# Attention by query groups, with the output projection and the normalised rows beside the scores, and weight casts by columns

## The chip, the cores and the metric

The kernel runs on all 8 cores of one Trainium2 chip, each with one sequence of 2048 tokens of width 1024 and no communication between them. The metric is the device time in microseconds of the slowest core, from the first instruction to the last. The profile shows one execution on the slowest core, core 3.

## The reference

Each core computes, for its 2048 x 1024 input x:

```python
x = x + 0.5 * ffn(layernorm(x))
x = x + attention(layernorm(x))       # one head of 128, causal, 2048 tokens
x = x + 0.5 * ffn(layernorm(x))

def attention(h):
    q, k, v = h @ wq, h @ wk, h @ wv
    s = where(causal, q @ k.T / sqrt(128), -inf)
    return (softmax(s) @ v) @ wo

def ffn(h):   # 32 experts of inner width 512, top 4 of 2 groups out of 4
    idx, w = route(h)                 # sigmoid of h @ router.T
    mixed = sum_k w[k] * down[idx[k]](silu(gate[idx[k]](h)) * up[idx[k]](h))
    return mixed + shared_down(silu(shared_gate(h)) * shared_up(h))
```

Both FFNs use the same weights.

## The kernel before

Every engine has a program written out by hand, and semaphores are the only order between engines. The tokens are 16 tiles of 128. The stages of a core, with their times in the profile, are: first LayerNorm and router (to 54 us), shared experts (to 270), the first expert pass of 96 slots of 128 tokens, three for each expert (to 1010), the merge of the expert outputs with the second LayerNorm and the projections q, k, v (to 1150), the attention (to 1221), output projection with the third LayerNorm and router (to 1293), the shared experts again (to 1484), the second expert pass (to 2163), and the last merge with the store of y.

**Weights.** `wall` holds the expert weights in float32: 128 rows of 12288 for each expert, gate and up in the first 8192 columns, down in the last 4096. POOL loads them with DMAs that cast to bfloat16 (`pool_sp_gu`, line 1221, and `pool_sp_dn`, line 1226). The down weights are also cast once, from DRAM to DRAM, into `wcache` in bfloat16 (`pool_convert`, line 1217), one DMA of 1024 KB written for each expert. Experts 20 to 31 are cast in the first shared stage (`EARLY = 20`), experts 0 to 19 in the middle: 8 of them right after the merge, 12 when row 13 of the third LayerNorm has been written. In the first pass experts under `EARLY` load their down weights from `wall` in float32, the others from `wcache`; in the second pass all load from `wcache`, issued by SyncE (`sp_down_rows`, line 1360), which first waits for all casts (line 1346). POOL's queue is in order: shared weights, casts, then the loads of the first experts and the gathers of token rows.

**Merge** (`dve_merge`, line 986). For each tile SyncE loads four rows of `pout_d` per token, and VectorE adds them with four instructions of 1024 columns. ScalarE makes the statistics (`act_stats`), VectorE the scale, ScalarE the normalised row (line 1078), TensorE 8 transposes (line 249), and ScalarE copies them to `xfm` (line 1085). After every four tiles TensorE projects q, k, v (`pe_proj`, lines 430 and 439) and ScalarE casts them (line 1133).

**Maxima** (`pe_at_max`, line 453; VectorE line 993). When all projections are there, TensorE computes for each of the 16 tiles all causal scores in one of two banks of 2048 columns, and VectorE reduces them to the negated row maximum. Split in a high and low part, transposed and spread (`mshift`), it enters the scores as one more matmul.

**Scores** (`pe_at_score`, `pe_at_ctx`, `act_attention`). Four groups of 512 queries; in group G there are 4G + 4 key tiles, 40 steps in all. A step is: scores of one key tile by 512 queries and the shift (lines 467, 469, a mask at line 472 on the diagonal), ScalarE's exp (line 1142), and two steps later the context (line 482) and, with a matrix of ones, the row sums spread over all partitions (line 484). At a group's end VectorE takes the reciprocal of 512 sums (line 1015) and scales the context (line 1017).

**Output and rows.** For each tile TensorE makes the output projection in two halves (`pe_at_out`, line 501), VectorE adds them (line 1024) and makes the statistics (lines 561 to 566), ScalarE the root (line 1061), VectorE the scale (lines 571, 574), ScalarE the normalised row, SyncE stores it to `xln_d` (line 1324) for the later gathers, TensorE transposes it, ScalarE copies it, and TensorE multiplies with the router (line 258). The rows have three buffers here.

In the shared stage (lines 299, 311, 329) VectorE also runs the routing, step by step, up to `rowi` at line 866, and SyncE spills seven tiles of x to `xs_d` (line 1331) to make room for weights.

## Time and profile before

| | us |
|---|---|
| median of 3 runs | 2307.51 (2306.34 to 2310.05) |
| profiled execution | 2301.97 |
| span of core 3 in it | 2300.4 |
| spans of the 8 cores | 2267.3 to 2300.4 |
| busy: TensorE, VectorE, ScalarE, POOL | 1767.3, 867.5, 565.5, 598.8 |
| DMA | 458.29 MB, mean 199 GB/s |

The busy times are sums over the whole span, and the stages have different limits, so a stage's own windows are to be read: the busy time of each engine, the granted TensorE clock (1.00 is 2.4 GHz), the DMA engines' busy share and what they moved, in GB/s written. In the timeline a row gives start, length, engine, line, operation, output and input, and in brackets how long the engine had been idle and what released it. "x8" means eight instructions merged in one row. The chain that ended last lies on DMA for 39% and on TensorE for 49% of the span.

### The profile page before, as it was taken

The page shows a single profiled execution, that of the slowest core. Times are in us where ns is not written, and L with a number is a line of the kernel's source. Part 1 is how long each engine was busy: PE and PEld are TensorE (multiplying, and loading weights), DVE is VectorE, ACT ScalarE, POOL GpSimd, SP SyncE. Part 2 cuts the span into 40 slices and gives each one's busy share as a digit, 9 for nine tenths or more (in the row PEclk, how much of TensorE's full clock was granted, in tenths as well). Part 3 has the DMA queues.
Part 4 walks back from the last instruction along what each step waited for, and adds up shares of the span by engine and source line. Part 5 has one row for each costly group of instructions (what it writes and reads, how often), then busy time and mean ns, then how long its engine had stood idle before and what let it go on. Part 6 is the DMA issues. An engine that isn't in the chain of part 4 may idle for free.

```text
span 2300.4 us, 30035 instructions; the slowest of 8 cores (2267.3 to 2300.4 us)
## 1 busy us (share of the span) xinstructions
PE 1767.3 (77%) x9739; PEld 862.9 (38%) x9739; DVE 867.5 (38%) x1497; ACT 565.5 (25%) x910; POOL 598.8 (26%) x666
## 2 busy tenths in 40 slices
PE   4999979887788998842575799989888888988400
PEld 3444334443344444421222444444444444444200
DVE  5565212222222222227556666322222222222266
ACT  6100012222122222226724400122222222222100
POOL 2000134333333444310100100144444344343100
PEclk9888778898898999975686799999999999999755
DMA  9999789999999999859897798789999999998398
GB/s 254 152 136 130 139 182 195 198 194 197 198 197 214 231 221 223 224 141 322 230 130 104 113 135 129 176 207 210 226 234 220 230 226 229 213 223 222 129 329 304
DMA packets 119205, 458.29 MB, mean 199 GB/s; under 512 B 44549, under 2 KB 44677, under 8 KB 97554
## 3 DMA queue, kind: packets, MB, share of 16 engines
q0 software_dynamic: 82704, 303.28, 72.0%
q1 hardware_dynamic: 34178, 144.71, 18.5%
q10 hardware_dynamic: 2176, 8.39, 1.1%
q8 instruction: 86, 1.41, 0.2%
q14 instruction: 61, 0.50, 0.1%
HBM read 1389.49 MB, written 158.33 MB: 673 GB/s over the span
## 4 chain that ended last, share of the span: by engine, by line
PE 49%; DMA 39%; DVE 7%; issue 3%; ACT 1%; ACTq 0%; POOL 0%; DVEq 0%; SPq 0%; POOLq 0%
DMA wT<-wall,idxwi 18%; PE pa L403 10%; PE pa L414 9%; PE pb L383 9%; DMA wT<-pout_d 7%; DMA x_sb<-wall,idxwi 5%; DMA xfm<-wall,idxwi 5%; PE pa L299 5%; PE pb L329 5%; PE pa L311 5%; DVE x_sb L986 3%; PE pb L353 2%; DMA x_sb<-x 1%; PE pb L362 1%; DMA wT<-wsh 1%
## 5 line engine op out<-in xcount | busy, mean ns | idle before, releaser
L955 DVE COPY hfm<-pb 128x512 bf16<-128x512 bf16 x192 | 81.5, 425 | 813.4 <-PE pb L362 813.4
L403 PE MATMUL pa<-wT,xgT 128*128 128x512 bf16 x912 | 250.3, 424 | 105.2 <-DMA wT<-wall,idxwi 103.1
L1124 ACT ACTIVATE sG<-pa 128x512 bf16<-128x512 f32 x192 | 114.7, 597 | 522.9 <-PE pa L403 522.9
L414 PE MATMUL pa<-wT,xgT 128*128 128x512 bf16 x912 | 220.8, 386 | 0.0
L383 PE MATMUL pb<-wT,hfm 128*128 128x512 bf16 x912 | 218.8, 383 | 0.0
L970 DVE TENSOR_TENSOR sG<-pa,sG 128x512 bf16<-128x512 f32 x192 | 132.8, 692 | 221.6 <-PE pa L414 221.6
L986 DVE SCALAR_TENSOR_TENSOR x_sb<-wT,w4a,x_sb 128x1024 f32<-128x1024 f32 x128 | 164.4, 1284 | 97.4 <-DMA wT<-pout_d 86.9
L403 PEld LDWEIGHTS pa<-wT,xgT 128*128 128x128 bf16 x912 | 93.6, 105 | 241.4 <-issue 163.1
L1114 ACT COPY spool<-pb 128x512 f32<-128x512 f32 x156 | 91.4, 586 | 238.4 <-PE pb L383 238.4
L1114 ACT COPY xfm<-pb 128x512 f32<-128x512 f32 x152 | 89.1, 586 | 235.9 <-PE pb L383 235.9
L947 DVE COPY xgT<-pb 128x1024 bf16<-128x1024 bf16 x192 | 132.7, 691 | 27.1 <-PE pb L353 17.6
L299 PE MATMUL pa<-xfm,wT 128*128 128x512 bf16 x512 | 136.2, 414 | 2.6 <-DMA wT<-wsh 2.6
L1210 POOL DMA_INDIRECT xln<-xln_d,rowi x78 | 80.2, 1028 | 213.2 <-PE pb L353 108.4
L311 PE MATMUL pa<-xfm,wT 128*128 128x512 bf16 x512 | 134.0, 409 | 0.0
L383 PEld LDWEIGHTS pb<-wT,hfm 128*128 128x128 bf16 x912 | 90.0, 99 | 110.2 <-issue 11.1
L329 PE MATMUL pb<-wT,hfm 128*128 128x512 bf16 x512 | 124.9, 408 | 7.4 <-DVE x_sb L920 5.1
L403 PE MATMUL pa<-xfm,xgT 128*128 128x512 bf16 x336 | 92.8, 426 | 49.1 <-DMA xfm<-wall,idxwi 49.1
L1210 POOL DMA_INDIRECT hfm<-xln_d,rowi x76 | 78.3, 1030 | 160.1 <-PE pb L353 105.6
L414 PEld LDWEIGHTS pa<-wT,xgT 128*128 128x128 bf16 x912 | 86.0, 100 | 83.9 <-issue 11.1
L1232 POOL DMA_INDIRECT wT<-wall,idxwi x76 | 76.6, 1007 | 156.9 <-ACT spool L1114 93.2
L1102 ACT ACTIVATE sG<-pa 128x512 bf16<-128x512 f32 x64 | 38.2, 597 | 320.7 <-PE pa L299 320.7
L249 PE MATMUL pb<-ident,xln 128*128 128x128 bf16 x208 | 25.1, 296 | 113.1 <-ACT xln L1078 113.1
(233 smaller groups left out, 2381.3 us busy)
## 6 DMA issues: line engine op xcount, KB each, us to landing
wT<-wall POOLq DMA_DIRECT2D x38, 2048.0 KB, 22.3
wT<-pout_d SPq DMA_DIRECT2D x22, 2048.0 KB, 16.8
wcache<-wall POOLq DMA_DIRECT2D x32, 1024.0 KB, 80.5
xfm<-wall POOLq DMA_DIRECT2D x14, 2048.0 KB
wT<-wcache SPq DMA_DIRECT2D x26, 1024.0 KB, 13.7
x_sb<-wall POOLq DMA_DIRECT2D x12, 2048.0 KB
wT<-pout_d SPq DMA_DIRECT2D x20, 1024.0 KB, 14.4
wT<-wall POOLq DMA_DIRECT2D x12, 1024.0 KB, 24.0
```

Of the source, the lines that this page charges most:

```text
L299: i_ = te.matmul(gps[:, 0:NTW], wT[:, 512 * kk + 128 * c:512 * kk + 128 * (c + 1)], xfm[:, T * kk + NTW * nt:T * kk + NTW * (nt + 1)], sta ...
L311: i_ = te.matmul(ups[:, 0:NTW], wT[:, o:o + 128], xfm[:, T * kk + NTW * nt:T * kk + NTW * (nt + 1)], start=(kk == 0), stop=(kk == KC - 1))
L329: i_ = te.matmul(pD[gi % 2][:, 0:512], hfm[:, NTW * ac + 128 * s_:NTW * ac + 128 * (s_ + 1)], wT_sb[2 * (ac // 4)][:, o:o + 512], start=(a ...
L383: i_ = te.matmul(pD[h2][:, 0:512], hT[k % 2][:, 128 * c:128 * (c + 1)], wL[b][:, o:o + 512], start=(c == 0), stop=(c == IC - 1))
L403: i_ = te.matmul(pGU[k % 2][:, 0:512], xT[:, 128 * kk:128 * (kk + 1)], wL[b][:, 512 * kk:512 * (kk + 1)], start=(kk == 0), stop=(kk == KC ...
L414: i_ = te.matmul(pGU[2 + k % 2][:, 0:512], xT[:, 128 * kk:128 * (kk + 1)], wL[b][:, 4096 + 512 * kk:4096 + 512 * (kk + 1)], start=(kk == 0 ...
L947: v.tensor_copy(out=xgT[:, 1024 * (k % 2):1024 * (k % 2 + 1)], in_=pT[:, 0:1024]).then_inc(S["sp_xt"], 1)
L970: v.tensor_mul(out=hb[q], in0=pGU[2 + q][:, 0:512], in1=sG[:, 512 * q:512 * (q + 1)]).then_inc(S["sp_mul"], 1)
L986: v.scalar_tensor_tensor(out=xt, in0=mgk[b][k], scalar=w4a[:, M:M + 1], in1=xt, op0=ALU.mult, op1=ALU.add).then_inc(S["mg_acc"], 1)
L1114: s.copy(out=mixsc[q][:, 512 * h2:512 * (h2 + 1)], in_=pD[h2][:, 0:512]).then_inc(S["sp_ev"], 1)
L1124: s.activation(out=sG[:, 512 * q:512 * (q + 1)], in_=pGU[q][:, 0:512], func=AF.Silu).then_inc(S["sp_act"], 1)
L1210: g.indirect_dma_start(out=xg[b], out_offset=None, in_=xln_d, in_offset=IndirectOffsetOnAxis(rowi[:, j:j + 1], 0), bounds_check=bound["tok ...
```

## The change

- **Casts.** `EARLY` is 22: ten experts (22 to 31) are cast early, 22 in the middle, all 22 issued at once after the shared weights. Each cast is four DMAs of 1024 columns.
- **Maxima.** Groups 0 to 2 are done beside the merge: scores in banks of 512 columns, one reduce for each bank, and a small reduce over a group's parts. Only group 3 (tiles 12 to 15) is left after the last projection.
- **Scores.** The row sums are matmuls with the exps as weights and 4 columns of `sel4`, so that they come out one per partition. There are three score banks instead of four and one context bank instead of two. ScalarE copies the context unscaled.
- **Output and rows.** The output projection of a group's tiles, transposes of normalised rows and the rows themselves stand at fixed steps of the score loop (tables `OUT_AT`, `ROOT_AT`, `NORM_AT`, `TR_AT`). VectorE's add multiplies by the reciprocal of the sum. ScalarE takes one root for four tiles. Rows have eight buffers. VectorE copies the transposes of tiles 0 to 7 and 12 to 15, ScalarE those of 8 to 11.

```diff
-EARLY = 20
+EARLY = 22
...
+    def pe_at_max(te, a):
+        te.wait_ge(S["at_pc"], 3 * (a + 1))
+        for p in range(ATP[a], ATP[a + 1]):
+            qi, b = ATM[p]
+            w = min(512, 128 * (qi + 1) - 512 * b)
+            ps = pD[p % 2]
+            if p >= 2:
+                te.wait_ge(S["at_m"], p - 1)
+            i_ = te.matmul(ps[:, 0:w], qfm[:, 128 * qi:128 * (qi + 1)],
+                           kfm[:, 512 * b:512 * b + w], start=True, stop=(b < a))
...
-        ps = pGU[n % 4][:, n0:512]
-        if n >= 4:
-            te.wait_ge(S["at_e"], n - 3)
+        ps = pGU[n % 3][:, n0:512]
+        if n >= 3:
+            te.wait_ge(S["at_e"], n - 2)
...
-        if j == 0 and G >= 2:
-            te.wait_ge(S["at_n"], G - 1)
-        te.matmul(pCtx[G % 2][:, n0:512], vtm[:, 128 * j:128 * (j + 1)],
+        if j == 0 and G >= 1:
+            te.wait_ge(S["at_n"], G)
+            te.wait_ge(S["at_rv"], G)
+        te.matmul(pD0[:, n0:512], vtm[:, 128 * j:128 * (j + 1)],
...
-        te.matmul(pSum[G % 2][:, n0:512], ones128[:, :], atr[n % 8][:, n0:512],
-                  start=(j == 0), stop=(j == 4 * G + 3)).then_inc(S["at_c"], 1)
+        for q in range(n0 // 128, 4):
+            i_ = te.matmul(pSm, atr[n % 8][:, 128 * q:128 * (q + 1)],
+                           sel4[:, 4 * q:4 * q + 4], start=(j == 0 and q == 0),
+                           stop=(j == 4 * G + 3 and q == 3))
+        i_.then_inc(S["at_c"], 1)
...
     def pe_attention(te):
-        pe_at_max(te)
+        pe_at_last_max(te)
         for n in range(len(ATB) + 2):
             if n < len(ATB):
                 pe_at_score(te, n)
             if n >= 2:
                 pe_at_ctx(te, n - 2)
-        te.wait_ge(S["at_n"], 4)
+            pe_at_slots(te, n)
+        for i in range(4):
+            pe_at_out(te, 12 + i)
+            pe_rows_tr(te, 8 + i)
+            if i == 1:
+                te.wait_ge(S["at_rv"], 4)
+            if i >= 1:
+                pe_routing(te, 1, 2 * i - 2)
+                pe_routing(te, 1, 2 * i - 1)
+        for i in range(4):
+            pe_rows_tr(te, 12 + i)
+            pe_routing(te, 1, 6 + 2 * i)
+            pe_routing(te, 1, 7 + 2 * i)
...
+    def dve_merge_ln(v, dv):
+        for t in range(TT + 1):
+            if t < TT:
                 dve_merge(v, 0, t)
             if t >= 1:
+                dve_scale(v, dv, 1, t - 1)
+            if t in (8, 12, 16):
+                dve_at_max(v, dv, t // 4 - 2)
...
+            v.wait_ge(S["at_o"], t + 1)
+            v.scalar_tensor_tensor(out=xt, in0=pO, scalar=rinv[:, t:t + 1], in1=xt,
+                                   op0=ALU.mult, op1=ALU.add).then_inc(S["at_oc"], 1)
+            v.wait_ge(S["at_oc"], t + 1)
+            dve_stats(v, dv, t)
+            if t % 4 == 0 and t >= 4:
+                dve_scale_group(v, dv, a - 1)
+            if 4 <= t < 12:
+                dve_rows_copy(v, t - 4)
...
     def act_attention(s):
...
+            for a in range(4):
+                if n == ATC[a] + 1:
+                    act_at_ctx(s, a)
+            for a in range(2):
+                if ROOT_AT[a] == n:
+                    act_rows_root(s, a)
+            for t in range(8):
+                if NORM_AT[t] == n:
+                    act_rows(s, t)
...
     def pool_convert(g, lo, hi):
         for e in range(lo, hi):
-            g.dma_start(out=wcache[128 * e:128 * (e + 1), :],
-                        in_=wall[128 * e:128 * (e + 1), 8192:12288]).then_inc(S["w_cv"], 16)
+            for c in range(4):
+                g.dma_start(out=wcache[128 * e:128 * (e + 1), 1024 * c:1024 * (c + 1)],
+                            in_=wall[128 * e:128 * (e + 1), 8192 + 1024 * c:
+                                     8192 + 1024 * (c + 1)]).then_inc(S["w_cv"], 16)
...
-            pool_convert(g, 0, 8)
-            g.wait_ge(S["ln_x"], 3 * TT - 2)
-            pool_convert(g, 8, EARLY)
+            pool_convert(g, 0, EARLY)
...
+    OUT_AT = [6, 8, 10, 12, 15, 18, 21, 24, 27, 31, 35, 39]
+    ROOT_AT = [15, 27]
+    NORM_AT = [16, 17, 19, 20, 28, 29, 31, 32]
+    TR_AT = [18, 20, 22, 24, 30, 32, 34, 36]
```

Three places show how the order moves. The first is TensorE at the end of the merge, in the changed kernel, from the transposes of tile 14 to the last maxima (line 252 transposes, 456 and 459 maxima of the groups, 433 and 442 projections, 472 the last maxima):

```order
L252 MATMUL pb<-ident,xg 128x128 x8
L456 MATMUL pb<-wT 128x512 x2
L456 MATMUL pb<-wT 128x128
L459 MATMUL pb<-maskq,ident 128x128
L456 MATMUL pb<-wT 128x512 x2
...
L456 MATMUL pb<-wT 128x512 x3
L459 MATMUL pb<-maskq,ident 128x128
L252 MATMUL pb<-ident,xln 128x128 x8
L433 MATMUL pa<-xfm,wT 128x512 x16
L442 MATMUL pa<-wT,xfm 128x128 x32
L472 MATMUL pa<-wT 128x512 x3
```

Before, the transposes of tile 15 followed those of tile 14 directly; now the twelve pieces of group 2 stand between them. On VectorE the same pieces (line 1049) come after the last scale (lines 600 and 603):

```order
L600 RECIPROCAL rstd<-rstd 128x1
L603 SCALAR_TENSOR_TENSOR nmrs<-nm,rstd 128x1
L1049 TENSOR_REDUCE mxp<-pb 128x1 x12
L1053 TENSOR_REDUCE mxn<-mxp 128x4
L1059 TENSOR_TENSOR hfm<-ident 32x16
L1063 TENSOR_REDUCE mxn<-pa 128x1
L1063 TENSOR_REDUCE mxn<-pb 128x1
```

Sixteen reduces stood there before; now a block of twelve short ones and four long ones, with the last projection between the two. The third place is ScalarE in the scores of group 2, from step 14 (line 1223 exps, 1232 the root of four tiles, 1242 rows):

```order
L1223 ACTIVATE spool<-pa 128x512 x2
L1232 ACTIVATE rstd<-lnt 128x4
L1223 ACTIVATE spool<-pa 128x512
L1242 ACTIVATE xln<-x_sb,nmrs,rstd 128x1024
L1223 ACTIVATE spool<-pa 128x512
L1242 ACTIVATE xln<-x_sb,nmrs,rstd 128x1024
L1223 ACTIVATE spool<-pa 128x512 x2
L1242 ACTIVATE xg<-x_sb,nmrs,rstd 128x1024
```

Before, exps alone stood there, and root and rows came after the last of them; now a root and four rows stand between five exps.

## Rows read from the trace of the kernel before

**Rows 1.** Windows by stage of core 3, the columns in the first line
```profile
core 3: us, PE busy (x) PEld busy (x) DVE busy (x) ACT busy (x) POOL busy (x), PEclk, DMA share, GB/s
220.00:300.00 80.00, 73.20 (x298) 31.25 (x299) 20.30 (x39) 8.31 (x14) 16.01 (x19) 0.79 0.77 140
270.00:1010.00 740.00, 626.42 (x3456) 308.54 (x3456) 174.05 (x289) 169.75 (x288) 285.50 (x301) 0.90 0.93 196
1010.00:1131.00 121.00, 28.23 (x211) 18.47 (x212) 85.69 (x94) 72.14 (x110) 2.28 (x3) 0.56 0.93 291
1175.00:1221.00 46.00, 45.51 (x176) 13.61 (x175) 12.15 (x6) 22.40 (x41) 0.00 (x0) 0.82 1.01 112
1221.00:1293.00 72.00, 34.51 (x290) 19.81 (x291) 54.66 (x130) 38.76 (x50) 6.14 (x12) 0.53 0.54 103
1245.00:1285.00 40.00, 21.40 (x187) 12.64 (x188) 32.70 (x83) 25.30 (x32) 0.35 (x1) 0.50 0.19 69
1293.00:1484.00 191.00, 177.62 (x873) 82.28 (x872) 116.29 (x253) 22.05 (x35) 6.61 (x8) 0.99 0.88 137
```

**Rows 2.** Timeline, POOL's issues of gate and up loads in the first pass: start, length
```profile
447.27 0.58 POOL L1221 DMA_DIRECT2D wT<-wall  x1 [0.32 <-issue]
...
744.58 0.58 POOL L1221 DMA_DIRECT2D x_sb<-wall  x1 [0.30 <-issue]
...
926.13 0.57 POOL L1221 DMA_DIRECT2D xfm<-wall  x1 [0.17 <-issue]
```

**Rows 3.** Timeline, VectorE in the first merge
```profile
1100.43 5.45 DVE L986 SCALAR_TENSOR_TENSOR x_sb<-wT,w4a,x_sb 128x1024 f32<-128x1024 f32 x4 [1.17 <-DMA wT<-pout_d]
...
1119.31 5.45 DVE L986 SCALAR_TENSOR_TENSOR x_sb<-wT,w4a,x_sb 128x1024 f32<-128x1024 f32 x4 [1.46 <-DMA wT<-pout_d]
```

**Rows 4.** Timeline, VectorE, the last scale and the maxima
```profile
1133.97 0.16 DVE L574 SCALAR_TENSOR_TENSOR nmrs<-nm,rstd 128x1 f32<-128x1 f32 x1
1150.46 0.29 DVE L993 TENSOR_REDUCE mxn<-pa 128x1 f32<-128x128 f32 x1 [16.33 <-PE pa L455]
...
1151.86 0.68 DVE L993 TENSOR_REDUCE mxn<-pb 128x1 f32<-128x512 f32 x1
...
1162.46 1.88 DVE L993 TENSOR_REDUCE mxn<-pa 128x1 f32<-128x1664 f32 x1
...
1168.25 2.28 DVE L993 TENSOR_REDUCE mxn<-pb 128x1 f32<-128x2048 f32 x1
```

**Rows 5.** Timeline, ScalarE in the scores
```profile
1176.04 1.28 ACT L1142 ACT_TABLE_LOAD   x1 [26.11 <-PE pa L472]
...
1213.06 0.60 ACT L1142 ACTIVATE spool<-pa 128x512 bf16<-128x512 f32 x1 [0.47 <-PE pa L469]
...
1214.13 0.60 ACT L1142 ACTIVATE spool<-pa 128x512 bf16<-128x512 f32 x1 [0.47 <-PE pa L469]
```

**Rows 6.** Timeline, TensorE's transposes of one tile, twice
```profile
1138.99 0.61 PE L249 MATMUL pb<-ident,xln 128*128 128x128 bf16 x8 [1.62 <-ACT xln L1078]
...
1258.57 1.01 PE L249 MATMUL pb<-ident,xln 128*128 128x128 bf16 x8 [1.56 <-ACT xln L1078]
```

**Rows 7.** Timeline, a tile of the output stage; last line, the chain of waits
```profile
1256.82 1.28 DVE L1024 TENSOR_TENSOR x_sb<-x_sb,pb 128x512 f32<-128x512 f32 x2
1257.08 1.24 ACT L1078 ACTIVATE xln<-x_sb,nmrs,rstd 128x1024 bf16<-128x1024 f32 x1 [0.29 <-DVE nmrs L574]
...
1260.46 1.29 DVE L1024 TENSOR_TENSOR x_sb<-x_sb,pb 128x512 f32<-128x512 f32 x2
...
1234.59 11.62 DMA xln_d<-xln
```

**Rows 8.** Timeline, casts on POOL and the first cached load on SyncE
```profile
1284.65 6.14 POOL L1217 DMA_DIRECT2D wcache<-wall  x12 [147.26 <-ACT xln L1078]
...
1410.67 0.32 SPq L1360 DMA_DIRECT2D x_sb<-wcache  x1
```

**Rows 9.** The page's costliest groups, VectorE's copy of 1024 columns
```profile
L947 DVE COPY xgT<-pb 128x1024 bf16<-128x1024 bf16 x192 | 132.7, 691 | 27.1 <-PE pb L353 17.6
```

More of the change, by code:

```diff
@@ L999, in dve_attention @@
                                op=ALU.subtract))
-        dv(v.tensor_tensor(out=diag2, in0=ident[0:32, 0:TT], in1=ident[0:32, TT:2 * TT],
-                           op=ALU.add))
         v.wait_ge(dv.sem, k)
@@ new lines, in act_rows_copy @@
+    def act_rows_copy(s, t):
+        s.wait_ge(S["ln_tr"], 2 * TT + t + 1)
+        s.copy(out=xfm3[:, :, 128 * t:128 * (t + 1)],
+               in_=pXb[:, 0:KC * 128].rearrange("p (c t) -> p c t", c=KC)).then_inc(
+                   S["ln_cp"], 1)
+    def act_attention(s):
+        for n in range(len(ATB) + 2):
+            if n < len(ATB):
+                act_at_exp(s, n)
+            for a in range(4):
[4 more added lines that the diff above has]
+                    act_rows_root(s, a)
+            for t in range(8):
+                if NORM_AT[t] == n:
+                    act_rows(s, t)
+        act_rows_root(s, 2)
+        act_rows(s, 8)
+        for t in range(9, 12):
+            act_rows(s, t)
+            act_rows_copy(s, t - 1)
+        act_rows_copy(s, 11)
+        act_rows_root(s, 3)
+        for t in range(12, TT):
+            act_rows(s, t)
```

290 lines of the change are left out of this document (172 added, 118 removed).

## The prediction

> **What bounds the kernel now.** I read the windows by stage first, then the issue times of the expert loads, then the timeline of VectorE, ScalarE and TensorE through the attention block. In the two expert passes the DMA engines are the limit: their share is 0.93 over the first pass and they move 196 GB/s [rows 1]. The cover differs by kind of load. Gate and up loads of experts whose down weights come in float32 follow each other every (744.58 - 447.27) / 12 = 24.8 us, those with down weights from the cache every (926.13 - 744.58) / 9 = 20.2 us [rows 2]. Between the passes no engine is a limit: from 1221 to 1293 TensorE is busy for 34.5 of 72 us at a granted clock of 0.53, about its lower level of 1.2 GHz, and VectorE for 54.7 [rows 1]. That stretch is a chain over tiles: VectorE needs 1260.46 - 1256.82 = 3.64 us a tile (two adds of 512, two statistics, the small ones), ScalarE, the transposes and the router follow it, and one row store of 11.62 us stood in the chain too [rows 7]. The casts are the DMA engines' work there: from 1175 to 1221 they write 112 GB/s at a share of 1.01, all of it casts, and from 1245 to 1285 the share is 0.19, since the second batch is only issued at 1284.65 [rows 1, 8].
>
> **The change, part by part.** Times are those of the profiled core 3.
>
> *Ten early casts, not twelve.* Two casts leave the start. Nothing waits for them: from 220 to 300 the share is 0.77 and TensorE is busy for 73.2 of 80 us [rows 1], so I take 0 (ends: 0, and -19, which is two casts of 1.05 MB at 112 GB/s if they were all on the path). Experts 20 and 21 now load their down weights in float32 in a pass that DMA bounds: 2 x (24.8 - 20.2) = **+9** (ends 0 and +12).
>
> *Maxima of groups 0 to 2 beside the merge.* VectorE gets 24 reduces of at most 512 instead of 12 long ones. One of 512 takes 0.68 us [rows 4]. Group 0 (about 2.5 us) comes after tile 8, group 1 (8 reduces, about 5.4) after tile 12. VectorE's idle time behind them is 1.17 and 1.46 us [rows 3], so the merge ends about 7.9 - 2.6 = 5 us later. Group 2 (12 reduces, 8.2 us plus waits, say 9.2) stands after the last scale, which ended at 1134.13 [rows 4]. On TensorE it stands ahead of the transposes of tile 15, and so of the last projection, with two banks in turn: what was free time of VectorE is now waited for. Those transposes began at 1138.99, 4.9 us behind that scale [rows 6]; now 9.2 behind it. With the 5.3 of the merge the projection and the first reduce after it come 5.3 + 9.2 - 4.9 = 9.6 later, at 1160.1. Ahead of it stand four scores instead of one, 0.8 more, and the last four reduces take from 1162.46 to 1170.53, 8.1 us [rows 4]. So the maxima end at 1169, not 1170.5: **-2**, where the 12 short rows that left the block (1150.46 to 1162.46) suggest -12. Ends: -11, with the group-2 reduces hidden, and +5.
>
> *Scores with more beside them.* Before: 46 us (1175 to 1221 [rows 1]), with 1.07 us a step of four matmuls of 512, the pitch of the exps [rows 5], so 0.27 each. Added on TensorE: 24 output matmuls x 0.27 = 6.5; 8 groups of transposes at about 0.75 (0.61 and 1.01 in [rows 6]) = 6; the single context bank waits at three group ends for ScalarE's copy, 3 x 0.6 = 2. The row sums become 136 matmuls of 4 columns with a weight load each in place of 40 of up to 512: -2. ScalarE gets, beside its exps of 0.60 [rows 5], eight rows of 1.24 [rows 7], three copies of 0.6, and twice a square root with a table load of 1.28 before and another after it [rows 5]. In steps 15 to 20 that is 6 x 0.6 + 4 x 1.24 + 2 x 1.28 + 0.2, plus some 2.4 of waiting for the group's scale, which VectorE makes only after the statistics of tile 4: 13.7 us beside TensorE's 9.5. Three score banks hide about 1.3, so TensorE loses 3 us in each of the two groups, 6 in all. Queued behind ScalarE's wait are the exps, and behind them the context matmuls. Sum **+18** (ends +6, where ScalarE never falls behind, and +32). VectorE's 12 tiles of 3.5 us and 8 copies of 0.7 fit into 62 us.
>
> The Trainium skill (ScalarE: Activation LUTs, What ACT_TABLE_LOAD costs) gives 1.28 us for the load and 1.38 us more for a drain at each switch of function set. By it the four switches in the scores would cost 5.5 us more, this term would be +23.5 and the sum -9.5. The load's length agrees with the trace [rows 5]; there the engine had been idle before it, so no drain shows.
>
> *The tail.* Before, 72 us from the last sum to the first shared matmul (1221 to 1293 [rows 1]). Now four tiles are left. Counted from the last context matmul: copy 0.8, output and its start 0.9, four tiles of VectorE. Tile 13's output stands behind the transposes of row 8, which wait for the root of group 2, so the first tile's round is 7.9 us and the others 3.5: the last statistics end near 19.8. Root and scale 0.9, first row 1.3; then transposes (0.8, with their start 1.0) and VectorE's copy (0.7 [rows 9]) share one PSUM bank, 4 x 1.75 = 7; the last two tiles' router 1. That makes 30. The reciprocals of 512 columns and the 11.6 us store go with it (eight row buffers instead of three). **-42** (ends -48 and -34).
>
> *Casts.* All 22 are issued at once, 88 DMAs of 1024 columns. POOL's issuing, half a microsecond each as in [rows 8], is covered by POOL's idle time. In order: shared weights until about 1175, 22 x 9.4 = 206 us of casts, row stores (4.2 MB) and spills (3.7 MB) some 26: end near 1410, about where the wait for all casts ends now (1410.67) [rows 8]. The expert pass would begin at 1293 - 2 + 18 - 42 + 191 = 1458 (191 us of shared experts at a clock of 0.99 [rows 1]). In between 6.8 MB for the first experts need 35 us at 196 GB/s: 13 us to spare, but the first loads queue behind each other where the engines were idle before, **+2** (ends 0 and +10). The cover of all this is idle DMA time; were it gone, each later microsecond of casts would be one of the kernel.
>
> Sum: +9 - 2 + 18 - 42 + 2 = **-15**. The profiled execution took 2301.97 us at a span of 2300.4; the median of the runs is 2307.51, 5.5 above it. I forecast 2307.5 - 15 = **2292.5**.
>
> **The rivals.**
> *The queue of casts sets the second pass (slower).* A piece of a row is now 4 KB read and 2 KB written, and a DMA writes 256 KB, not 1 MB. For it: the engines are at 1.01 while casts run [rows 1], so any cost per piece adds time. Against: loads of pout_d, whose rows are 4 KB, move 291 GB/s from 1010 to 1131 at a share of 0.93 [rows 1], so pieces of 4 KB as such are not slow. If pieces make the casts x% slower, 2.1 us come for each per cent, 13 us are spare, and 15 + 5 more must be eaten: above 16% the kernel is slower than before. At 20%: 41 - 13 = 28, so 2320.5. Its place is the wait of SyncE for all casts and then TensorE's first waits in the second pass. The Trainium skill (DMA: Bandwidth & Descriptors, Bandwidth) asks for DMAs of 1 MiB or more for 75% of peak; no run here shows the smaller size in a full queue. Chance 0.16.
> *ScalarE bounds the scores.* If it falls behind twice as far as I reckon (switches of function that cost more than the load, a later scale), TensorE loses 14 us instead of 6 and the sum is -7: 2300.5. For: ScalarE's 13.7 against 9.5 above; against: ScalarE is busy for only 22.4 of 46 us now [rows 1]. Chance 0.20.
> *A denser block runs at the higher clock.* The clock granted from 1221 to 1293 is 0.53 and in the scores 0.82 [rows 1], although it is 0.99 once TensorE is busy all the time. If it is near 1.0 in the block, half-speed steps at its head and transposes and projection at its end save some 12 us: 2280. Against: the tail still waits for VectorE. Chance 0.15.
> *The overlap does not come about*, the outputs waiting until scores end, since each needs VectorE's add of the one before: then +18 would stay small and the tail long, near 2303. The slots are two to four steps apart, 2.7 to 5 us, against VectorE's 3.5 us, so only group 0 is tight. I count it into ScalarE's case.
>
> **How the numbers follow.** My forecast has 0.49, the three rivals 0.16, 0.20, 0.15. Within 0.2%, 4.6 us, counts as the same: about what a measurement of this kernel can tell from no change. Faster: all of 0.49 and 0.15 and 0.14 of ScalarE's case: 0.78. Same: 0.05 of that case and 0.02 of the casts': 0.07. Slower: 0.15. The range takes in the clock's case (2280) with some of its spread, 2275, and ScalarE's with a later merge or a late first load, 2310; it leaves out most of the casts' case.
>
> **What would show it.** Right: expert loads 20 and 21 at a 24.8 us pitch; the last reduce near 1169 + 9; scores of 60 to 66 us; 30 us from the last context matmul to the shared experts; SyncE's first cached down load less than 20 us ahead of the pass, and shares near 1 without the hole. Wrong: gaps of TensorE before context matmuls above 10 us in sum (ScalarE); casts under 100 GB/s and TensorE waiting for weights at the start of the second pass (casts); a shared stage at a lower clock than 0.99, which I have not counted.

## The result and the profile after

The changed kernel takes 2303.67 us (median of 21 runs, 2297.03 to 2360.59), the kernel before on the same chip 2312.03 (21 runs). The ratio is 0.9961, 95% interval 0.9946 to 0.9977: 9 us faster. On a second chip it was 0.9947 (0.9928 to 0.9967), 12 us. Of each kernel the comparisons leave out the executions in which one half of the chip ran at a lower clock. The profiled execution took 2297.16 us; its slowest core is core 7, with a span of 2295.6 us.

The stages of core 7 answer to [rows 1]: merge, projections and maxima, scores, tail, shared experts.

```profile
core 7: us, PE busy (x) PEld busy (x) DVE busy (x) ACT busy (x) POOL busy (x), PEclk, DMA share, GB/s
1025.00:1140.00 115.00, 36.88 (x235) 21.18 (x236) 90.99 (x106) 71.56 (x109) 0.00 (x0) 0.56 0.86 280
1140.00:1180.00 40.00, 22.06 (x144) 10.93 (x141) 19.91 (x28) 11.29 (x17) 38.37 (x76) 0.74 0.91 135
1180.00:1257.00 77.00, 64.47 (x359) 24.75 (x360) 37.99 (x71) 37.86 (x58) 8.80 (x18) 0.66 1.11 126
1257.00:1289.00 32.00, 14.74 (x206) 11.08 (x205) 18.68 (x35) 15.70 (x17) 0.00 (x0) 0.55 1.01 127
1289.00:1479.00 190.00, 177.38 (x872) 82.09 (x870) 116.19 (x253) 22.19 (x35) 6.42 (x8) 0.99 0.95 151
```

The tail went from 72 to 32 us, as forecast, and the DMA engines' hole of 0.19 is gone. The scores went from 46 to 77 us, at a granted clock of 0.66 instead of 0.82. TensorE's waits in them were 2.8 + 0.4 us on core 7 before; now:

```profile
PE pb L502 <- DVE rinv L1093: 5.5, 2, 3.4
PE pb L523 <- DVE xfm L1083: 4.9, 3, 3.1
PE pa L486 <- DVE sG L1076: 2.8, 1, 2.8
```

Each line gives the sum, the number of waits and the longest; the third, 2.8 us for the shifts, stood there before. The second is TensorE's transposes waiting for VectorE's copy of the tile before, which empties their one bank. The first line is new in kind. A group's first context matmul waits for the reciprocal of the last group's sums (0.18 us), since both use one bank, and the reciprocal stands on VectorE behind an output tile of 3.2 us:

```profile
1201.29 0.39 PE L488 MATMUL pa<-sG,ones 32*128 32x512 bf16 x1
...
1201.59 1.28 DVE L1097 SCALAR_TENSOR_TENSOR x_sb<-pb,rinv,x_sb 128x1024 f32<-128x1024 f32 x1
...
1204.69 0.15 DVE L595 TENSOR_SCALAR lnt<-mv 128x1 f32<-128x1 f32 x1
1204.79 0.18 DVE L1093 RECIPROCAL rinv<-pa 128x4 f32<-128x4 f32 x1
...
1205.12 0.58 PE L502 MATMUL pb<-spool,wT 128*128 128x512 bf16 x1 [3.45 <-DVE rinv L1093]
...
1205.65 0.59 PE L486 MATMUL pa<-wT 128*128 128x512 bf16 x1
```

Before the wait a matmul of 512 columns takes 0.39 us in this view, after it 0.59: the granted clock goes from 0.87 (1200 to 1205) to 0.50, and is back only after 1220:

```profile
1200.00:1205.00 5.00, 1.67 (x8) 0.45 (x6) 4.45 (x10) 1.57 (x3) 0.00 (x0) 0.87 1.02 83
1205.00:1210.00 5.00, 4.88 (x22) 1.46 (x22) 1.52 (x2) 2.72 (x4) 0.00 (x0) 0.50 1.23 113
...
1215.00:1220.00 5.00, 5.00 (x27) 2.12 (x27) 4.12 (x7) 3.96 (x6) 0.00 (x0) 0.50 1.11 108
1220.00:1225.00 5.00, 4.22 (x37) 2.02 (x35) 3.45 (x6) 1.75 (x4) 0.00 (x0) 0.92 1.21 145
```

The tail (core 7) ran as forecast. The last statistics end at 1278.1 us, 20.8 after the last context matmul (forecast 19.8), and the last four tiles' transposes and VectorE's copies, which share one bank, follow each other every 1.95 us (forecast 1.75):

```profile
1277.94 0.15 DVE L595 TENSOR_SCALAR lnt<-mv 128x1 f32<-128x1 f32 x1
...
1283.71 0.69 DVE L1083 COPY xfm<-pb 128x1024 bf16<-128x1024 bf16 x1 [1.26 <-PE pb L523]
1285.66 0.69 DVE L1083 COPY xfm<-pb 128x1024 bf16<-128x1024 bf16 x1 [1.26 <-PE pb L523]
```

In the merge VectorE was busy for 91 of 115 us. The reduces of a group's maxima are short, but TensorE feeds them through two banks with gaps (those of group 1, where the granted clock was 0.50 from 1117 to 1125 us):

```profile
1117.86 0.89 DVE L1049 TENSOR_REDUCE mxp<-pb 128x1 f32<-128x512 f32 x2 [1.45 <-PE pb L456]
1119.39 1.02 DVE L1049 TENSOR_REDUCE mxp<-pb 128x1 f32<-128x512 f32 x2 [0.64 <-PE pb L456]
1120.92 1.16 DVE L1049 TENSOR_REDUCE mxp<-pb 128x1 f32<-128x512 f32 x2 [0.51 <-PE pb L456]
1122.44 1.29 DVE L1049 TENSOR_REDUCE mxp<-pb 128x1 f32<-128x512 f32 x2 [0.37 <-PE pb L456]
```

Single executions differ by several microseconds in the expert passes, and by more between chips. So terms are read from means over the eight cores, kernel against kernel on one chip. "Front" is from the last merge instruction to the first score, the tail from the last context matmul to the shared experts. Both kernels on the second chip:

| us, mean of 8 cores | before | changed | difference | forecast |
|---|---|---|---|---|
| first expert pass | 775.4 | 768.8 | -6.6 | +9 |
| merge, then front | 103.8 + 44.7 | 113.0 + 40.6 | +9.2 - 4.1 | -2 |
| scores | 45.7 | 76.6 | +30.9 | +18 |
| tail | 71.2 | 31.7 | -39.5 | -42 |
| shared experts, entry of the second pass | 191.5 | 190.7 | -0.8 | +2 |
| the rest | | | -0.6 | 0 |
| sum | | | -11.5 | -15 |

The sum is near, but only the tail was sized well: a first pass 16 us better than forecast hid a merge 7 and scores 13 us worse.

### The profile page after: what moved, and what is told of

It is laid out like the page before. It is cut to its first block, busy times and chain, and to the rows that moved or that the text cites. A ratio compares the mean times of both kernels' runs of the same rounds, so it can differ in the third digit from the quotient of the medians.

```text
span 2295.6 us, 30230 instructions; the slowest of 8 cores (2272.2 to 2295.6 us)
## 1 busy us (share of the span) xinstructions
PE 1727.5 (75%) x9835; PEld 855.0 (37%) x9835; DVE 858.1 (37%) x1480; ACT 552.9 (24%) x894; POOL 649.0 (28%) x766
## 4 chain that ended last, share of the span: by engine, by line
PE 47%; DMA 39%; DVE 7%; issue 4%; ACT 2%; ACTq 0%; POOL 0%; DVEq 0%; SPq 0%; POOLq 0%
DMA wT<-wall,idxwi 21%; PE pa L406 10%; PE pa L417 8%; PE pb L386 8%; DMA wT<-pout_d 6%; DMA x_sb<-wall,idxwi 5%; PE pa L302 5%; DMA xfm<-wall,idxwi 4%; PE pa L314 4%; PE pb L332 4%; PE pb L356 2%; DVE x_sb L1040 2%; DMA x_sb<-x 1%; PE pb L365 1%; PE pa L433 1%
## 5 line engine op out<-in xcount | busy, mean ns | idle before, releaser
L406 PE MATMUL pa<-wT,xgT 128*128 128x512 bf16 x912 | 246.4, 419 | 133.2 <-DMA wT<-wall,idxwi 129.6
L417 PE MATMUL pa<-wT,xgT 128*128 128x512 bf16 x912 | 217.9, 382 | 0.0
L386 PE MATMUL pb<-wT,hfm 128*128 128x512 bf16 x912 | 215.4, 379 | 0.8 <-DVE hfm L1009 0.8
L302 PE MATMUL pa<-xfm,wT 128*128 128x512 bf16 x512 | 127.1, 393 | 5.7 <-DMA wT<-wsh 5.7
L314 PE MATMUL pa<-xfm,wT 128*128 128x512 bf16 x512 | 123.8, 386 | 0.0
L332 PE MATMUL pb<-wT,hfm 128*128 128x512 bf16 x512 | 115.1, 383 | 10.3 <-DVE x_sb L974 7.9
L1366 POOL DMA_INDIRECT wT<-wall,idxwi x76 | 76.5, 1007 | 124.8 <-ACT spool L1195 67.8
L1375 POOL DMA_INDIRECT pout_d<-spool,srow x78 | 79.2, 1016 | 77.4 <-ACT spool L1195 56.1
```

Of the source, the lines that this page charges most:

```text
L302: i_ = te.matmul(gps[:, 0:NTW], wT[:, 512 * kk + 128 * c:512 * kk + 128 * (c + 1)], xfm[:, T * kk + NTW * nt:T * kk + NTW * (nt + 1)], sta ...
L314: i_ = te.matmul(ups[:, 0:NTW], wT[:, o:o + 128], xfm[:, T * kk + NTW * nt:T * kk + NTW * (nt + 1)], start=(kk == 0), stop=(kk == KC - 1))
L332: i_ = te.matmul(pD[gi % 2][:, 0:512], hfm[:, NTW * ac + 128 * s_:NTW * ac + 128 * (s_ + 1)], wT_sb[2 * (ac // 4)][:, o:o + 512], start=(a ...
L386: i_ = te.matmul(pD[h2][:, 0:512], hT[k % 2][:, 128 * c:128 * (c + 1)], wL[b][:, o:o + 512], start=(c == 0), stop=(c == IC - 1))
L406: i_ = te.matmul(pGU[k % 2][:, 0:512], xT[:, 128 * kk:128 * (kk + 1)], wL[b][:, 512 * kk:512 * (kk + 1)], start=(kk == 0), stop=(kk == KC ...
L417: i_ = te.matmul(pGU[2 + k % 2][:, 0:512], xT[:, 128 * kk:128 * (kk + 1)], wL[b][:, 4096 + 512 * kk:4096 + 512 * (kk + 1)], start=(kk == 0 ...
```

## The experiments

Ratios are to the kernel before on the same chip, with 95% intervals. Chips differ (its medians were 2288.2, 2315.3, 2304.6, 2287.9 and 2285.4 us in five sets), so first passes are compared inside a set only. Stages are means over eight cores of one profiled execution.

| | ratio | first pass | merge | front | scores | tail | shared |
|---|---|---|---|---|---|---|---|
| set 1: e1_recip | 0.9922 (0.9895 to 0.9949) | 754.5 | 112.8 | 40.6 | 66.9 | 29.5 | 190.6 |
| e2_early20 | 0.9983 (0.9963 to 1.0004) | 765.7 | 109.5 | 40.6 | 76.7 | 31.7 | 190.6 |
| e3_rows | 1.0184 (1.0154 to 1.0215) | 754.2 | 112.8 | 40.5 | 76.6 | 50.5 | 226.4 |
| e4_castonly | 0.9966 (0.9944 to 0.9989) | 756.3 | 105.4 | 44.9 | 45.1 | 71.2 | 191.8 |
| set 2: b_again | 1.0037 (1.0003 to 1.0071) | 775.4 | 103.8 | 44.7 | 45.7 | 71.2 | 191.5 |
| a_again | 0.9947 (0.9928 to 0.9967) | 768.8 | 113.0 | 40.6 | 76.6 | 31.7 | 190.7 |
| b_cols20 | 1.0026 (1.0000 to 1.0052) | 775.9 | 103.0 | 44.4 | 45.7 | 70.7 | 191.8 |
| b_rows22 | 0.9966 (0.9936 to 0.9996) | 768.4 | 105.7 | 44.4 | 45.8 | 72.4 | 192.0 |
| set 3: e6_recip2 | 0.9922 (0.9895 to 0.9949) | 762.5 | 112.7 | 40.5 | 67.0 | 33.0 | 190.5 |
| e7_maxlast | 0.9928 (0.9900 to 0.9955) | 763.1 | 105.8 | 44.6 | 75.4 | 32.3 | 191.5 |
| e8_both | 0.9918 (0.9884 to 0.9951) | 764.6 | 105.7 | 44.9 | 72.3 | 33.7 | 191.9 |
| e9_early24 | 1.0043 (1.0016 to 1.0070) | 778.8 | 110.5 | 40.5 | 76.6 | 31.7 | 194.2 |
| set 4: e10_fill | 0.9929 (0.9902 to 0.9956) | 754.1 | 111.3 | 40.4 | 72.2 | 33.1 | 190.4 |
| e11_newton | 0.9927 (0.9905 to 0.9949) | 754.5 | 112.7 | 40.7 | 71.0 | 30.8 | 190.9 |
| e12_fillnewton | 0.9944 (0.9916 to 0.9971) | 753.9 | 111.7 | 40.4 | 72.6 | 30.8 | 190.5 |
| e13_afterfill | 0.9939 (0.9914 to 0.9964) | 753.6 | 112.5 | 40.5 | 76.6 | 31.7 | 190.7 |
| set 5: e14_fillpre | 0.9905 (0.9868 to 0.9942) | 756.0 | 111.8 | 40.4 | 61.3 | 32.9 | 190.6 |
| e15_all | 0.9875 (0.9841 to 0.9908) | 751.8 | 104.0 | 45.0 | 62.5 | 30.3 | 191.1 |

b_again is the kernel before once more: an unchanged kernel in few runs came out 0.4% off, so differences of 0.3% between two kernels need a trace behind them.

### The scores: reciprocals queued on VectorE

In short (the first two lines are a sketch of VectorE's order, the last two are code):

```diff
-  VectorE: ... t3, r1, t4 ...       (t: output tile, r: reciprocal of a group's sums)
+  VectorE: ... t2, r1, t3, t4 ...
-    OUT_AT = [6, 8, 10, 12, 15, 18, 21, 24, 27, 31, 35, 39]
+    OUT_AT = [6, 8, 10, 14, 17, 20, 22, 26, 29, 32, 34, 38]
```

Roots, row tiles and transposes moved by two or three steps as well.

> The change, with the reciprocal of a group's row sums moved ahead of the last output tile of the group before in VectorE's order, and that tile's out projection moved from one step ahead of the group's end to one step behind it (other slots shifted by 2 to 3 steps to fit); nothing computed differs. Theory (TensorE idles 3.45 and 2.02 us for these reciprocals and then works at the half clock for some 15 us each time): the two gaps are under 1 us, the scores stage takes 58 to 66 us instead of 76.6 in the mean of the cores, and the kernel takes 0.990 to 0.993 of the time before. Rival A (ScalarE, with its table loads and row tiles, sets the pace): scores 73 to 77 us, ratio 0.995 to 0.997. Rival B (the transposes and small products are simply more work on TensorE than before): gaps gone but scores still over 70 us.

Measured: one such wait of 1.3 to 1.7 us is left on a core (at the first group end on some, at the second on others, at both on one), scores 66.9 us, tail 29.5, ratio 0.9922. That is 9.7 us off the scores, for the reciprocal's new place and the moved slots together. Rival A is out, since ScalarE's work was all still there, and so is B. The scores end just above the range given.

### The cast part

e2_early20 sets `EARLY = 20` in the change. e3_rows makes each cast one DMA again. e4_castonly is the kernel before with both cast edits. b_cols20 and b_rows22 are the kernel before with one of them each, and e9_early24 sets 24 in the change.

> The change with 20 instead of 22 experts whose down weights the first sparse pass reads in float32; twelve instead of ten are cast at the start. Theory (the 6.9 us that the first pass took longer are the two float32 experts): first pass back to 760 us (from 767), start unchanged, kernel 0.992 to 0.994 of before. Rival (pass 1 is paced by the DMA queue's order or by drift between profiled executions): pass 1 stays at 766 to 768 and the ratio at 0.995 to 0.997.

Measured: 765.7 us, but the three kernels with 22 beside it took 754.2 to 756.3. The 22 experts do not cost 7 us there; they save 10. The ratio of 0.9983 is above both ranges.

> The change with each cast of an expert's down weights as one transfer (128 rows of 4096) instead of four column blocks of 1024. Theory (casts are off the path in both forms): ratio 0.995 to 0.997, first cached load at 1410 to 1430 us, no stage moves by over 2 us. Rival (the smaller pieces slow the queue, 123.6 us from issue to landing): first cached load over 15 us earlier, shared stage or scores shorter by 3 us or more, ratio under 0.995. Rival on the other side (whole rows hold other transfers up, so columns are worth something): stages with row stores or gathers 3 us or more longer, ratio over 0.998.

Measured: 1.0184. Both the theory and the first rival fail; the rival on the other side holds, at ten times its size. The first rival is not all wrong: in the mean of the cores the casts of the middle take 257 us from the first issue to the last landing, and 279 us by columns in the change. SyncE's first cached load came no earlier (1416 us against 1415). The tail is 19 us longer and the shared stage 36. The DMA issues of core 7 from 1130 to 1500 us, in the change:

```profile
xln_d<-hfm SPq DMA_DIRECT2D x6, 256.0 KB, 14.8
xln_d<-xgT SPq DMA_DIRECT2D x4, 256.0 KB, 16.2
```

and in e3_rows, with whole-row casts:

```profile
wcache<-wall POOLq DMA_DIRECT2D x17, 1024.0 KB, 179.4
...
xln_d<-hfm SPq DMA_DIRECT2D x6, 256.0 KB, 59.9
xln_d<-xgT SPq DMA_DIRECT2D x4, 256.0 KB, 71.1
```

The row stores are the same (last column: median us from issue to landing). The stores from the two other buffers land after 37.4 and 50.4 us. So beside casts of four times the size the medians are 37 to 71 us instead of 14 to 16, and buffers come free that much later. The edit changes the length of a row's piece and the size of a DMA (256 to 1024 KB) together; which of the two holds the stores up is not separated. ScalarE's next row tile waits for its buffer, then VectorE's routing for a buffer that is still being stored, and TensorE for both (waits of e3_rows, core 7):

```profile
ACT xgT L1242 <- DMA xln_d<-xgT: 17.4, 2, 8.7
...
DVE wT L678 <- DMA xln_d<-hfm: 28.7, 1, 28.7
```

So the column form is what lets casts run under the rows. In the kernel before casts ran beside only the first three or so and the last two of the sixteen row stores (11.6, 9.0, 6.0, 14.3 and 23.0 us on core 3, 2 to 4 us between), and there it is worth nothing:

> The kernel before with casts by columns and still 20 float32 experts (twelve casts at the start). The cast part as a whole gave 0.9966. Theory now: the columns are what gives it, since small pieces let the loads, stores and gathers of the first pass through between them: ratio 0.995 to 0.998, as with 22. Rival (two casts fewer at the start give it): ratio 0.999 to 1.001.

> The kernel before with whole-row casts and 22 float32 experts (ten casts at the start). Theory (columns give the gain; two more float32 experts cost 0 to 9 us): ratio 1.000 to 1.004. Rival (fewer casts at the start give it): ratio 0.995 to 0.998.

> The kernel before with only the cast part of the change: column blocks, and 22 instead of 20 experts in float32 in the first pass (casts for the second still in two batches, 8 and 14). Theory: pass 1 +7 to +9 us, start 0, the rest within 2 us, ratio 1.003 to 1.005. Rival (the casts have no price of their own, and the 6.9 us of pass 1 come from elsewhere): ratio 0.999 to 1.001.

Measured: 1.0026, 0.9966 and 0.9966. The theories of all three fail. The gain comes from 22 experts, not from columns. The row for it was there before, on another core than the one I read. The second expert's weights lie in the queue behind the casts (TensorE, core 0 of b_again, 20 experts):

```profile
251.97 1.89 PE L414 MATMUL pa<-wT,xgT 128*128 128x512 bf16 x8
266.87 3.57 PE L403 MATMUL pa<-xfm,xgT 128*128 128x512 bf16 x8 [13.01 <-DMA xfm<-wall]
```

and of b_rows22:

```profile
252.75 2.15 PE L414 MATMUL pa<-wT,xgT 128*128 128x512 bf16 x8
254.73 1.89 PE L403 MATMUL pa<-xfm,xgT 128*128 128x512 bf16 x8
```

With 20 experts all eight cores of b_again, b_cols20 and e2_early20 have this wait, 7.9 to 14.8 us. With 22 no core waits over 1.1 us there in b_rows22, the change and a_again. In the profile before six cores have it (6.6 to 11.5 us), while cores 2 and 3 reached the pass some 25 us later than the others, when the weights had landed; their granted clock had been 0.81 through the shared stage, where core 0 had 0.98 to 1.00.

The pass can be split by its 96 slots, at VectorE's copy of a slot's rows (means over the cores, sets 1 and 2). The fourth slot comes 32.1 to 33.7 us into the pass with 20 experts and 17.3 to 18.4 with 22: 14 to 16 us earlier. From the 55th to the 67th slot, around experts 20 and 21, the pass takes 85.4 to 86.8 us with 20 and 91.3 to 94.8 with 22. That is the price of two float32 experts: 6 to 8 us kernel against kernel, where 9 were forecast.

> The change with 24 experts in float32 in the first pass and 8 casts at the start. Theory (with 20, TensorE waited 13.0 us for the second expert's weights behind the casts; with 22 no such wait is left, and each further float32 expert costs the pass 4.6 us): first pass 5 to 10 us longer than the change's 768.8, ratio 0.997 to 1.000. Rival (each cast away from the start is worth more than a float32 load, wherever the queue stands): first pass another 5 to 8 us shorter, ratio 0.991 to 0.994.

Measured: 778.8 us against 762.5 to 764.6 in the three kernels beside it, and 1.0043, above both ranges. Once the wait is gone, two more float32 experts cost 15 us in the mean of that execution's cores, but cores 5 to 7 had a mean clock of 0.861 to 0.871 in it where cores 0 to 3 had 0.878; on the latter the pass is some 11 us longer. Around the two experts themselves (61st to 73rd slot) it is 94.0 us against 85.1 and 86.1, about 8 more. SyncE's first cached load comes at 1443.5 us in the mean, and the shared stage is 3.5 us longer. So both prices exist, and of 20, 22 and 24 experts 22 is the fastest.

The two repeats:

> The kernel before, unchanged, for stage times on the same chip as the runs beside it. Ratio 0.998 to 1.002. If the first pass takes 754 to 757 us here too, the 6.9 us that it took longer in the profile of the change are spread between executions and not the price of two float32 experts; if it takes 749 or less beside 756 in the kernels with 22, they are.

> The change, unchanged, on the same chip as the runs beside it: ratio 0.994 to 0.998; scores 76.6 and tail 31.7 us as in its first profile (these had no spread over cores). Open is the first pass: 767 again (a price of the change) or 755 (spread).

Measured: 1.0037 and 0.9947, first passes 775.4 and 768.8 us. In the first two profiles it was 760.1 before and 767.0 in the change, the other way round. There too the change was ahead at the fourth slot, by 10.4 us, and paid 8.5 us around experts 20 and 21; the remaining 9 us or so are spread over slots that the change does not touch, and their cause is open.

### The maxima beside the merge

All sixteen maxima after the last projection, as before:

```diff
-                    if t % 4 == 2 and t >= 4:
-                        pe_at_max(te, t // 4 - 1)
...
-        for qi in range(12, TT):
+        for qi in range(TT):
```

> The change with the row maxima as in the kernel before: all sixteen after the last projection, on the two halves of PSUM, none beside the merge. Theory (VectorE has no idle time in the merge, so each reduce and each wait for TensorE there is paid in full, and more than the maxima after the projections give back): merge 103 to 105 us instead of 113.0, from the last merge instruction to the scores 44 to 46 us instead of 40.6, ratio 0.002 below the change's. Rival (the 9 us of the merge are something else, the projections moved by a tile): merge 109 to 113, front 44 to 46, ratio 0.002 above the change's.

Measured: 105.8 + 44.6 against 113.0 + 40.6: the overlap costs 7.2 us and gives 4.0 back. The ratio, 0.9928, is as expected; its distance to the change's is inside the intervals, so the stages carry this, not the ratio. The theory's reason is not right as it stands: VectorE waits 34 us for `pout_d` in the merge before, and 30 in the change's, so some 3.5 us of the maxima did fit in. And 2 of the 9.2 us are not the maxima's: without them the merge takes 103.0 to 103.8 us with 20 experts and 105.4 to 105.8 with 22. Why is not shown.

### What is left in the scores

e6_recip2 moves r1 ahead of t2 and spaces most outputs three steps apart. Roots, rows and transposes move with them. e8_both adds e7's edit. e10_fill puts 22 matmuls of 512 columns, read by nobody, into TensorE's two waits before the scores. e13_afterfill does that to the change alone. e11_newton works out the roots on VectorE (two steps of Newton's method), so that ScalarE has no table load among the exps. e12_fillnewton is e11 with e10's edit.

```diff
+        te.wait_ge(S["at_m"], ATP[3] + 3)
+        for i in range(12):
+            te.matmul(pGU[3], kfm[:, 0:128], qfm[:, 0:512], start=True, stop=True)
         te.wait_ge(S["at_hl"], 1)
```

> The change with the reciprocal of group 1's sums ahead of output tile 2 (not only of tile 3), and the out projections at steps 6, 9, 14, 17, 20 and so on, three apart, so that VectorE is never a tile behind at a group's end. In the first version one wait of 1.3 to 1.7 us was left (at the first group end), the granted clock fell to 0.50 behind it and stayed there for some 20 us. Theory: that wait goes, the clock stays at 1.00 from about 17 us into the scores, and the scores take 56 to 61 us (66.9 in the first version, 76.6 in the change); ratio 0.986 to 0.990. Rival (the clock falls for the lighter load of small matmuls, not for the wait): no wait over 1 us, but a clock of 0.50 to 0.60 from the 20th to the 40th us all the same, scores 64 to 67 us, ratio 0.991 to 0.993.

Measured: the wait is gone, but the scores take 67.0 us, 65.3 on six cores and 72.2 on two. The theory fails; the rival has time and ratio right, but not the reason, as the clock rose on six cores under the same load. On core 3 the clock stood at 0.50 for 50 us with TensorE busy 4.6 to 5.0 of each 5 us; on core 4 it rose after 15 us and fell again at a wait of 1.31 us for an exp, where ScalarE was busy 4.99 of 5 us.

> Both edits of the two runs beside it: reciprocals and out projections spaced so that nothing waits at a group's end, and all row maxima after the last projection. If the gains add: ratio 0.984 to 0.988 and spans of the stages as in the two; if the scores, which then start 5 us earlier and deeper in the casts, give it back: no better than the first of them.

Measured: 0.9918, scores 72.3. Merge and front gave their 2.6 us, the scores took 5.3 back.

> The evenly spaced version (out projections three steps apart), with 22 matmuls of 512 columns whose result nobody reads put into TensorE's two waits before the scores (4.1 and 2.9 us, for VectorE's last reduce and for the shifts). They add work and move nothing else. Theory (the scores' excess is for the most part TensorE at 0.50 granted clock, which it enters by those two waits): the scores' first 15 us run at a clock near 1.00 and the stage takes 50 to 58 us on all cores, where it took 65.3 to 72.3; waits for ScalarE (exps, row tiles) take the place of part of it. Rival (the clock in the scores doesn't depend on what TensorE did in these waits): first 15 us at 0.50, scores 65 to 72 us, ratio as before, 0.991 to 0.993.

> The change itself with only the 22 filling matmuls. Theory (two separate losses, the clock at the start and the waits for reciprocals with the clock behind them): the first group boundary is reached some 8 us earlier, but the waits for the reciprocal are then longer, since VectorE's tiles set that time: scores 68 to 74 us instead of 76.6. Rival (as for the first run): 76 to 77 us.

Measured: scores 72.2 and 76.6. In e10_fill that is 5.2 us more than without the filling: the theory fails, and the rival's numbers nearly hold. In e13_afterfill the rival holds. The filling did bring the clock to 1.00, for 3 us; then TensorE waited 1.05 us for the first exp, and the clock stayed at 0.50 (e10_fill, core 7):

```profile
1142.40:1147.40 5.00, 4.10 (x19) 1.52 (x17) 3.94 (x6) 0.00 (x0) 5.00 (x12) 1.00 0.98 130
1147.40:1152.40 5.00, 3.92 (x22) 1.60 (x23) 0.00 (x0) 2.82 (x5) 5.00 (x11) 0.77 1.02 146
1152.40:1157.40 5.00, 4.79 (x19) 1.37 (x18) 0.18 (x1) 2.27 (x4) 4.03 (x8) 0.50 0.99 111
...
1182.40:1187.40 5.00, 5.00 (x26) 1.84 (x25) 3.64 (x8) 4.24 (x7) 0.00 (x0) 0.50 0.99 104
```

So neither run tried a fast start beyond 3 us. The cores of a_again differ in it by themselves, and there a faster start only makes the wait for the reciprocal longer: core 7 had 0.86 in the slice where core 3 had 0.50, waited 3.45 instead of 1.53 us, and both took 76.5 to 76.7. In the change VectorE's tiles set the pace up to that wait.

> The evenly spaced version with the square roots of the rows' variances worked out on VectorE in seven small operations a group, so that ScalarE has neither roots nor table loads among the exps (its row tiles come two to three steps earlier). Theory (in that version ScalarE is the next bound where TensorE has its full clock: it was busy 4.99 of 5 us in one slice and a context matmul waited 1.31 us for an exp there, behind which the clock fell): that wait goes, scores 60 to 66 us, less apart between cores; tail 1 to 3 us shorter. Rival (table loads are hidden): no stage moves by over 1 us.

> Both edits, the filling matmuls before the scores and the roots on VectorE. If waits and clock are all of the excess: scores 48 to 55 us, tail 30 to 32, ratio 0.985 to 0.988, the fastest so far. If VectorE's twelve tiles of 3.2 us and eight copies are then the bound: 55 to 60 us with TensorE waiting for output tiles or copied transposes.

Measured: scores 71.0 (65.6 on two cores, 72.7 to 73.0 on six) and 72.6, tails 30.8. The tail gains its 2 us; the scores, 67.0 without the roots on VectorE, come out 4 us longer in e11: on six cores (two in e6_recip2) TensorE's clock stood at 0.50 for their first 35 to 40 us, and a faster ScalarE doesn't help there. The two cores that had their clock back after 16 us took 65.6, much as such cores did with the roots on ScalarE (65.3). Neither theory nor rival of e11 fits as a whole, and the scores of e12 are above both of its ranges.

e14_fillpre adds to e10_fill one exp of a single column ahead of the scores, so that the table load is done before. e15_all has every edit named so far.

```diff
     def act_attention(s):
+        s.activation(out=rinv[:, 0:1], in_=lnt1[:, 0:1], func=AF.Exp)
```

> The spaced version with filling matmuls, and with one exp of a single column on ScalarE ahead of the scores, so that the table load of 1.28 us that stood between the first score and the first exp lies before them (the column is overwritten before it is read). In the version without it TensorE entered the scores at 1.00 granted clock, waited 1.05 us for that exp at 3 us, and stood at 0.50 for the next 40 us although busy 4.7 to 5.0 of each 5 us. Theory (that wait is what loses the clock): no wait over 0.8 us in the first 15 us, clock 1.00 there, scores 58 to 66 us instead of 72.2. Rival (the clock falls there without a wait too): 0.50 from the 4th us on, scores 70 to 73 us.

Measured: on five cores the clock held for 25 us and the scores took 58.4 to 58.9 us (core 3):

```profile
1156.70:1161.70 5.00, 4.90 (x32) 2.02 (x32) 0.18 (x1) 2.92 (x7) 5.00 (x11) 1.00 1.07 129
...
1176.70:1181.70 5.00, 4.91 (x42) 2.15 (x40) 4.37 (x10) 3.69 (x6) 0.00 (x0) 1.00 0.98 122
1181.70:1186.70 5.00, 3.27 (x17) 1.46 (x17) 3.98 (x9) 4.99 (x9) 0.00 (x0) 0.67 1.12 114
```

The last line is again ScalarE, busy 4.99 of 5 us. On the other three the clock fell 3 us into the scores all the same, with no wait of TensorE over 0.1 us there, and they took 65.6 us. So the first exp's wait is one thing that goes with losing the clock and not the only one: in e10_fill, e12_fillnewton and e13_afterfill, which have the wait, it fell within 3 us on all 24 cores, in e14_fillpre and e15_all, which do not, on 3 of 16. The theory holds for five cores of eight.

> All edits together: spaced outputs with the reciprocals ahead, filling matmuls, the early table load, roots on VectorE, and all row maxima after the last projection. Theory: merge 103 to 106, front 44 to 46 and tail 31 us as in the single runs, scores 52 to 62 if the clock holds at the start, ratio 0.984 to 0.990, the fastest version. Rival: scores 70 to 75 us as in the other versions with filling, ratio 0.991 to 0.995, so that none of these edits is worth its place beside the first.

Measured: 0.9875 (0.9841 to 0.9908), 2255.14 us against 2285.41. It is the fastest version, at merge 104.0, front 45.0, tail 30.3 and scores 62.5 us, half a microsecond above the expected range.

## Why the prediction was right and where it failed

**Size.** The direction is right and the time lies inside the range, but the gain is not the one forecast: 9 us (12 on the second chip) for 15, and 2303.67 is 11 above the forecast of 2292.5, whose base was a median of 2307.51 where the longer series gives 2312.03. The range was kept by errors of opposite sign, -16 on the first pass and +20 on merge and scores, which is luck.

**The tail** is what pays: -39.5 us for a forecast of -42, through the chain that was forecast. The queue of casts held nothing in the second pass: SyncE's first cached load came at 1426.5 us on core 7, the pass began at 1479. That is 53 us of room, where the prediction's sign said under 20. The slower rival, pieces of 4 KB that slow the queue, costs nothing for that reason, and not because it is false: beside stores and spills the casts took 22 us longer by columns than by rows, and the room took them in. The same pieces let everybody else through (e3_rows). The Trainium skill (DMA: Bandwidth & Descriptors, Bandwidth) asks for DMAs of 1 MiB or more to reach 75% of peak. In the scores of the kernel before, where casts have the queue to themselves, the rule decided nothing: 114 GB/s in the mean of eight cores with DMAs of 1024 KB, and 114 with 256 KB (b_cols20).

**"Two casts leave the start. Nothing waits for them" (0) is the step that failed on the first pass.** The mechanism was written down as the lower end, -19, and set aside on a window of core 3, which came late. It measured -14 to -16. The +9 for the float32 loads was near: 6 to 8. Net: -6.6 (a_again to b_again), -7.5 (b_rows22 to b_cols20) and -10.7 us (set 1), not +9. The prediction also took the column form as a risk only; it is the condition of the tail's gain, worth 55 us here.

**"Maxima beside merge" (-2).** The later merge was mis-sized: +9.2 instead of +5. About 7 are the maxima's (e7_maxlast), whose reduces come with waits for TensorE at 0.50, some 3 us for group 1, that the sum left out; about 2 come with the 22 experts. The front gave 4.1 where 7 was counted.

**"Scores with more beside them" (+18) was the largest miss: +30.9.** The step "VectorE's 12 tiles of 3.5 us and 8 copies of 0.7 fit into 62 us" adds up busy times, and they do fit; what it leaves out is order. The reciprocal stands behind a tile and TensorE behind the reciprocal: 5.5 us of waits on core 7, priced at nothing. Moving it, with the slots around it, brought 9.7 us. The other part is that every matmul was priced at the full clock, 0.27 us, while the granted clock was 0.50 in most slices and 0.66 in the mean. With the queue's waits gone and the clock held at the start on most cores (e14_fillpre) the scores take 61.3 us, 67.0 - 61.3 = 5.7 less than with the waits alone gone, and 15.6 more than before, near what was forecast for the work. Inside that one run the cores that kept the clock took 58.4 to 58.9 and the others 65.6: 7 us. So of the 31 us some 10 went with the order, 6 with the clock at the start, and some 15 are the work with what is left of waits and low clock. This split is rough: a wait and the low clock behind it come together, and the profiles are from different chips. The term's upper end of +32 did take in 30.9, but for another reason, ScalarE falling behind.

**Rivals.** "ScalarE bounds the scores" was named with a wait for its work; TensorE's waits for it were 0.2 to 0.5 us each in the scores of core 7, 1.1 in sum, and up to 1.6 each on cores 3, 5 and 6. Those before context matmuls came to 6.1 us in sum on core 7, under the 10 of the sign, and 5.5 of them were for VectorE. It does bound stretches once TensorE has its full clock. Its table loads cost 1.28 us each [rows 5] and nothing more: exp, load, root, load and exp follow at once (ScalarE, core 7 of the change).

```profile
1206.92 0.60 ACT L1223 ACTIVATE spool<-pa 128x512 bf16<-128x512 f32 x1 [4.24 <-PE pa L488]
1207.54 1.28 ACT L1232 ACT_TABLE_LOAD   x1
1208.84 0.21 ACT L1232 ACTIVATE rstd<-lnt 128x4 f32<-128x4 f32 x1
1209.37 1.28 ACT L1223 ACT_TABLE_LOAD   x1 [0.33 <-PE pa L488]
```

The Trainium skill (ScalarE: Activation LUTs, What ACT_TABLE_LOAD costs) puts a drain of 1.38 us beside each load. The load's length agrees; the drain does not: 0.02 us lie between exp and load, and 0.02 between load and root. "A denser block runs at the higher clock" came out the other way, 0.66 in the scores for 0.82: the block has more waits, and stayed at 0.50 for most of its first 40 us.

## What to carry to other kernels

Work that fits into an engine's idle time by the sum can still hold another engine by its order: for each short instruction that another engine waits for, ask what stands ahead of it in its own queue. A transfer in the background is priced by what it delays. Here casts cut into four parts cut that delay to between a quarter and two fifths, so read store and load landings, on every core and not on the slowest alone. A total near the forecast proves no term; compare stage by stage, on one chip.

## What was unexpected of the hardware

- Store landings of the same 256 KB (medians by buffer) went from 2 us with no casts, to 14 to 16 us beside casts of 1024 columns, to 37 to 71 us beside casts of 4096.
- TensorE's granted clock stayed at 0.50 (1.2 GHz) for up to 50 us while it was busy 4.6 to 5.0 of each 5 us (e6_recip2, core 3), and on six other cores of that execution rose after 16 us of the same work. The same program, e14_fillpre, kept 1.00 for 26 us on five cores and lost it after 3 us on three, without a wait. What decides between the two is open.
- Filling TensorE's waits with idle matmuls held the clock at 1.00 across them, but where the next wait followed at once the scores took 72.2 us, 5.2 more than without it, and where it didn't 61.3, 5.7 less.
